# A graph layer and mixture of experts: weight copies shared out anew between VectorE and ScalarE

### What is the reference?

```python
def _L0_ffn_ref(x, Wg, bg, bias, W1, b1, W2, b2):
    ...
    x_flat = x.reshape(-1, D_MODEL)          # 8192 tokens of 128
    gate_logits = x_flat @ Wg + bg + bias    # 8 experts
    topk_vals, topk_idx = jax.lax.top_k(gate_logits, TOP_K)   # TOP_K = 2
    topk_w = jax.nn.softmax(topk_vals, axis=-1)
    combine = (jax.nn.one_hot(topk_idx, NUM_EXPERTS, dtype=x.dtype) * topk_w[..., None]).sum(axis=1)
    h = jax.nn.relu(jnp.einsum('td,edh->teh', x_flat, W1) + b1)   # 128 to 256
    y = jnp.einsum('teh,ehd->ted', h, W2) + b2                    # 256 to 128
    out = jnp.einsum('ted,te->td', y, combine)
    return out.reshape(x.shape)
...
x = x + _L0_gnn_ref(_layernorm(x, axis=-1), adj, ...)
x = x + _L0_ffn_ref(_layernorm(x, axis=-1), ...)
```

### Which lines change?

VectorE copies all four parts of the first expert as before, and in a second instruction parts 2 and 3 of the second expert. ScalarE copies parts 0 and 1 of the second expert, and waits before it for the first layer of the tile that last used the buffer, not for the second. VectorE reads two numbers a tile, ScalarE one. TensorE's instructions and waits are the same.

```diff
--- before.py
+++ after.py
@@ -343,7 +343,7 @@
                     begin(i, i)
                 step(*[at(i - j) for j in range(stages)])
 
-        def expert_numbers(eng, n, i, stage, k):
+        def expert_numbers(eng, n, i, stage, lo, hi):
 
             first, count = n - stage, U
             if isinstance(n, int):
@@ -351,10 +351,10 @@
             if not count:
                 return {}
             _, numbers = nc.values_load_multi_w_load_instructions(
-                table[0:1, bass.ds(first, count), 1 + k], engines=[eng.engine], min_val=0, max_val=E - 1,
+                table[0:1, bass.ds(first, count), 1 + lo:1 + hi], engines=[eng.engine], min_val=0, max_val=E - 1,
                 skip_runtime_bounds_check_because="the table was made with numbers of experts alone")
             slot = first if isinstance(n, int) else i - stage
-            return {(slot + t) % U: numbers[t] for t in range(count)}
+            return {(slot + t) % U: numbers[(hi - lo) * t:(hi - lo) * (t + 1)] for t in range(count)}
 
         FOLDS = 4
         fold_banks = [bank_z, bank_g, bank_l, bank_r]
@@ -715,12 +715,12 @@
             experts = {}
 
             def load_experts(n, i):
-                experts.update(expert_numbers(act, n, i, 1, 1))
+                experts.update(expert_numbers(act, n, i, 1, 1, 2))
 
             def place_weights(g):
-                after(act, y_made, g.n - (U - 1))
-                act.activation(w_two[g.out][:, 1].rearrange("p i h -> p (i h)"),
-                               w_all[:, bass.ds(experts[g.out], 1), :, :].rearrange("p e i h -> p (e i h)"),
+                after(act, h_made, g.n - (U - 1))
+                act.activation(w_two[g.out][:, 1, 0:2].rearrange("p i h -> p (i h)"),
+                               w_all[:, bass.ds(experts[g.out][0], 1), 0:2, :].rearrange("p e i h -> p (e i h)"),
                                ACT.Copy).then_inc(w_placed_too, 1)
 
             def tiles(g0, g1, g2, g3):
@@ -1032,12 +1032,14 @@
             experts = {}
 
             def load_experts(n, i):
-                experts.update(expert_numbers(dve, n, i, 0, 0))
+                experts.update(expert_numbers(dve, n, i, 0, 0, 2))
 
             def place_weights(g):
                 after(dve, y_made, g.n - (U - 1))
                 dve.tensor_copy(w_two[g.out][:, 0].rearrange("p i h -> p (i h)"),
-                                w_all[:, bass.ds(experts[g.out], 1), :, :].rearrange("p e i h -> p (e i h)")
+                                w_all[:, bass.ds(experts[g.out][0], 1), :, :].rearrange("p e i h -> p (e i h)"))
+                dve.tensor_copy(w_two[g.out][:, 1, 2:4].rearrange("p i h -> p (i h)"),
+                                w_all[:, bass.ds(experts[g.out][1], 1), 2:4, :].rearrange("p e i h -> p (e i h)")
                                 ).then_inc(w_placed, 1)
 
             def tiles(g0, g1, g2, g3, g4):
```

### Where does the old version spend its time?

One profiled execution on the slowest core, in us unless ns is written; L12 is line 12 of the kernel. 1 busy time (PEld: TensorE's weight loads), 2 busy tenths in 40 slices (PEclk: granted clock), 3 DMA queues, 4 the chain that ended last, 5 costly groups with the idle time before them and its releaser, 6 DMA issues. The chain is left out here.

```text
span 542.9 us, 13459 instructions
## 1 busy us (share of the span) xinstructions
PE 409.9 (75%) x3661; PEld 320.2 (59%) x3661; DVE 418.5 (77%) x1539; ACT 374.3 (69%) x948; POOL 269.3 (50%) x459
## 2 busy tenths in 40 slices
PE   2885876777678677867976821499998999999991
PEld 2533654565456555655764520487787787878881
DVE  3468678977887798879787658288888898888892
ACT  4625675576656665765664530499999999999990
POOL 6304355665466556555655463144555554554552
PEclk9979588858785878687677765599999999999996
DMA  7913133413331333143101000223333222211100
GB/s 236 332 39 99 38 114 122 137 44 116 117 116 56 116 121 111 47 131 121 40 21 36 10 27 16 66 84 102 109 101 85 65 70 70 70 44 43 37 4 1
DMA packets 50132, 45.00 MB, mean 83 GB/s; under 512 B 5904, under 2 KB 39338, under 8 KB 50101
## 3 DMA queue, kind: packets, MB, share of 16 engines
q1 hardware_dynamic: 45110, 35.99, 22.1%
q0 software_dynamic: 4992, 8.68, 4.8%
HBM read 33.96 MB, written 12.51 MB: 86 GB/s over the span
## 5 line engine op out<-in xcount | busy, mean ns | idle before, releaser
L564 POOL DMA_INDIRECT out_dram<-yo,rows_in x92 | 92.5, 1006 | 100.5 <-DVE yo L1029 69.3
L722 ACT ACTIVATE w_two<-w_all 128x1024 f16 x92 | 105.0, 1141 | 0.0
L537 POOL DMA_INDIRECT sorted_rows<-pay,slot x64 | 64.0, 1000 | 27.1 <-issue 26.8
L1215 PE MATMUL bank_a<-th,w_two 128*128 128x128 f16 x368 | 67.5, 221 | 7.6 <-DVE tl L1011 6.0
L1016 DVE SCALAR_TENSOR_TENSOR hl<-bank_a,hh 128x512 f16<-128x512 f32 x92 | 63.3, 688 | 12.7 <-ACT hh L713 12.2
L1085 PE MATMUL bank_z<-adj_t,sxn 128*128 128x512 f32 x128 | 68.5, 685 | 0.0
L1217 PE MATMUL bank_a<-th,w_two 128*128 128x128 f16 x368 | 67.4, 221 | 0.0
L1216 PE MATMUL bank_a<-tl,w_two 128*128 128x128 f16 x368 | 67.3, 221 | 0.0
L703 ACT ACTIVATE tn<-rows_in 128x128 f32<-128x128 f32 x92 | 52.4, 570 | 17.9 <-DMA rows_in<-sorted_rows 17.8
L713 ACT ACTIVATE hh<-bank_a 128x512 f16<-128x512 f32 x92 | 61.7, 671 | 1.0 <-PE bank_a L1217 0.9
L1100 PE MATMUL bank_g<-w_neigh_s,z_t 128*128 128x128 f32 x128 | 26.8, 374 | 45.4 <-DVE z_t L806 45.4
(11 more groups left out here) (229 smaller groups left out, 1391.1 us busy)
## 6 DMA issues: line engine op xcount, KB each, us to landing
adj_s<-in_adj_dram SPq DMA_DIRECT2D x16, 1024.0 KB, 6.4
rows_in<-sorted_rows SPq DMA_DIRECT2D x92, 68.0 KB, 1.8
x_s<-in_x_dram SPq DMA_DIRECT2D x16, 256.0 KB, 2.8
xr_s<-in_x_dram SPq DMA_DIRECT2D x16, 256.0 KB, 2.7
sorted_rows<-blank_rows SPq DMA_DIRECT2D x29, 68.0 KB
out_dram<-yo,rows_in POOLq DMA_INDIRECT x92
w1f<-in_L_ffn_W_dram SPq DMA_DIRECT2D x1, 1024.0 KB
sorted_rows<-pay,slot POOLq DMA_INDIRECT x64, 2.3
```

Source lines behind the costliest of these rows:

```text
L537: pool.indirect_dma_start(sorted_rows[:, :], bass.IndirectOffsetOnAxis(ap=slot[g.par][:, t:t + 1], axis=0), pay[g.par][:, t, :], None).the ...
L564: pool.indirect_dma_start(out_rows, bass.IndirectOffsetOnAxis(ap=rows_in[:, n % RING, TOKEN:TOKEN + 1].bitcast(I32), axis=0), yo[n % U][:] ...
L722: act.activation(w_two[g.out][:, 1].rearrange("p i h -> p (i h)"), w_all[:, bass.ds(experts[g.out], 1), :, :].rearrange("p e i h -> p (e i ...
L1215: pe.matmul(o, rest, th[g.par][:], start=True, stop=False)
```

### How long did it take before?

| | before |
|---|---|
| median of 3 runs | 545.42 us (542.55 to 547.31) |
| profiled execution | 544.61 us |
| its span | 542.9 us |
| VectorE busy | 418.5 us (77%) |
| TensorE matmul busy | 409.9 us (75%) |
| ScalarE busy | 374.3 us (69%) |
| GpSimd busy | 269.3 us (50%) |
| ScalarE weight copy, line 722 | 92 times, 1141 ns each |
| VectorE weight copy, line 1039 | 92 times, 424 ns each |

### What was expected?

The prediction took ScalarE as the limit before (1.96 us a tile) and VectorE after: 1.86 + 0.09 = 1.95 us. Over 92 tiles it gains 1 us, giving 544 us, range 535 to 557 us.

### Did it help?

Change in run time: +2.1%.

The changed kernel took 561.32 us (median of 4 runs, 555.53 to 564.04), the kernel before 546.37 us beside it: a ratio of 1.021 (95% interval 1.011 to 1.031). In the later comparison, on one chip with three of the experiments, it took 560.21 us against 544.3 us, a ratio of 1.029 (1.020 to 1.038). It is slower by 2 to 3%. Some executions are slower as a whole than others of the same kernel; the ratios compare the fast ones alone, so the first is not the quotient of the medians, and the profiled execution after is a slow one.

What follows compares the result with a forecast made beforehand.

Steps and rivals of the forecast that it cites:

- who sets the pace before: Expert-stage loop over 92 tiles: ScalarE, busy 40.00 of 40 us, sets the pace at 1.96 us a turn.
- VectorE's work: VectorE's turn in the expert loop: 1.66 us plus 0.20 us for 512 more copied columns, 1.86 us.
- the balance: Expert loop: VectorE's 1.95 us a tile, reads included, against ScalarE's 1.96 before; gain 1 us over 92 tiles.
- the term for the reads: VectorE's stalls reading expert numbers every four tiles: 0.06 to 0.12 us a tile, 0.09 in the sum.
- The other side: Reading eight numbers takes VectorE twice as long, unhidden: 0.2 us a tile, near 562 us; slower by over 1%: 0.25.

### Why was the prediction wrong?

The prediction forecast 544 us (535 to 557) with "within 1%" as the likeliest outcome; measured were 561.32 us, slower by 2 to 3%.

**The main cause.** VectorE now reads eight expert numbers for four tiles instead of four. That one instruction takes 2.00 us instead of 0.97 us, and VectorE starts none of the work that stands behind it until it has ended: three reads that ended at 444.8, 453.4 and 462.0 us were followed by the next VectorE instruction at 444.93, 453.46 and 462.09. With the longer read alone, copies as before, the kernel took 561.94 us against 544.3 us; with the new copies and four numbers it took 540.66 us.

**Right: who sets the pace before.** The prediction put ScalarE there. It was busy 40.00 of 40 us at 1.96 us a tile, and half its copy leaves that path. After the change it is busy 31.29 of 40 us and waits for TensorE.

**Right: VectorE's work.** I put its turn at 1.66 + 0.20 = 1.86 us. The trace after has 1.85 us where no read interrupts it, and 0.21 us for the new copy. The Trainium skill gives a built-in one-source operation about 75 ns beyond its columns, in "Vector Engine (DVE) Microarchitecture Reference", section "Measured stream behaviour on trn2". The trace agrees roughly with such a fixed part: the starts are 0.33 us apart over 1,024 columns and 0.21 us over 512, which leaves 0.09 us at zero columns.

**Right only for a read as long as before: the balance.** My sum was 1.95 us a tile for VectorE against 1.96 us for ScalarE before, "ScalarE's relief is nearly all eaten by VectorE". With both copies on VectorE and four numbers read the ratio was 0.997 (0.992 to 1.002), so this part held: 366 instructions of VectorE from 380 to 500 us, six for a tile, are 1.97 us a tile, of which 0.12 us are pauses. I had put the pauses at 0.09 us. The wait row that I used has 10 of them with 3.2 us; five more, with 4.1 us, stood in the row that puts them down to TensorE.

**Wrong: the term for the reads.** The step that failed is "Eight numbers are read now instead of four, for one instruction as before, perhaps a little longer", and with it the 0.09 us a tile of pauses. A read is one instruction, but it is priced by the number: 2, 4, 8 and 12 numbers took 0.62, 0.97 (1.11 in one kernel), 2.00 and 2.89 us. Between 380 and 500 us the changed kernel issued 329 instructions of VectorE, six for a tile, thus a tile in 2.19 us; less the 1.85 us of an uninterrupted turn that is 0.34 us of pause a tile, not 0.09. Three stops in twelve tiles, 1.72, 1.10 and 1.12 us beyond the usual distance, give 0.33 us. The difference of 0.25 us is 23 us over 92 tiles. My sum with it is 2.19 x 92 against 1.96 x 92, 21 us more, of which 15.8 us show between the first and the last copy: with the slower start of the loop in both kernels the mean step grew from 2.03 to 2.20 us. The missing row could have been had: the trace of the kernel before holds the last read of ScalarE, of a single number for the last tile, beside its usual reads of four:

```profile
L353 ACTq TENSOR_LOAD <-table x24: 299/891/1002, 342.1 to 524.3; - x24
```

0.30 us for one and 0.89 us for four say that the price grows with the count. I counted the read's pauses and did not ask for its duration.

**The other side was named, and too cheaply.** The slower case, a read twice as long that the second copy doesn't hide, was stated at "0.2 us a tile" and 562 us. That is what happened, and it had a chance of only 0.25.

**A second error, in my first account of the cause.** I thought that the longer read would cost little in the kernel with the old copies, since VectorE had 0.3 us of slack a tile there. It cost 17.6 us (561.94 against 544.3). Slack is not saved up: VectorE waits for ScalarE's `hh` on each tile, so it can't be ahead when the pause comes; it catches up afterwards at 1.66 us a tile, while ScalarE has lost 2.33 us in twelve tiles and, being full, can't win it back.

**What the loss depends on.** A pause costs what the read lasts beyond the work queued ahead of it. Two numbers read before each tile make 2.5 us of reading for four tiles instead of 2.0 us, and that kernel took 536.2 us against 543.6 us (ratio 0.983), with only 0.5 us of pauses before `ya` between 380 and 500 us. In the changed kernel, work queued before the read covered about 0.5 us of a read of 2.07 us where the loop turns back (442.7 to 443.20, when `ya` would have started) and about 0.95 us of the next of 2.00 us (451.4 to 452.35).

**Left open.** With twelve numbers the kernel took 590.78 us, 30.6 us over the changed kernel, of which the read's growth (0.89 us, 23 times) gives 20 us. In its trace the granted clock fell behind stops of TensorE (mean 0.89 in the loop instead of 1.00), and VectorE waited for `hh` for 0.10 us a tile more, 9 us over 92 tiles. There were 8 stretches of lower clock from 380 to 500 us and one such wait behind each of them, which points to the clock as the reason; no experiment tested it.

### What carries over to other kernels?

A register read is work on the engine's queue: look up its duration, multiply by the values it brings, and ask what is queued ahead of it to cover it. When work moves from one engine to another, count the addresses that move with it. Several short reads, each behind enough queued work, can be free where one long read isn't, even if they sum to more; and a long pause on an engine with slack on average still stops a full engine that it feeds.

### What did the runs show of the hardware that was not expected?

- Reading numbers from a table in SBUF into VectorE's registers took 0.62 us for two, 0.97 to 1.11 us for four, 2.00 to 2.09 us for eight and 2.89 us for twelve: about 0.23 us each and 0.17 us besides (from 0.62 and 2.89 us).
- During a read VectorE went through what was queued before it and started nothing that stood behind it, though its input was there: `ya` started at 444.93, its matmul had ended at 443.84, the read of 2.07 us began at 442.7. The Trainium skill describes in "Advanced Engine Details and Errata", section "Sequencer Loop", a queue that takes engine instructions, and control instructions carried out beside it. The trace agrees that queued work runs on: in the reads at 451.4 and 460.0 us the two copies queued before each ran while it was under way. It says too that further engine instructions can be read and queued while such a control instruction is carried out; here no instruction behind a long read started before its end, and if the read is such an instruction the measurement decides.
- After a stop of 2.07 us TensorE ran for some 3.2 us with its matmuls about 0.11 us apart instead of 0.06 (granted clock 0.55 from 446 to 448 us in the kernel with twelve numbers), at 1.2 GHz instead of 2.4. There two of the three stops in twelve tiles were followed by such a stretch. In the changed kernel a stop of 1.70 us was followed by no such stretch: the granted clock was 1.00 from 446 to 450 us.
